# A pairwise-interaction tower on one core: VectorE folds 26 quad groups in place of 15

## What was changed

VectorE also folds more groups. In the second and third piece it folds each third quad group (10 of 28 in each piece) in place of each fourth (7 of 28), and in the first piece, where it folded none, each fourth from the eighth group on (5 groups). The last piece keeps its one fold on VectorE and its 27 on GpSimd. In all VectorE does 26 folds in place of 15, each an addition of 128x1024 values in SBUF, and TensorE sums 11 halves fewer, which is 4 matmuls (8 instructions) for each. Lags and the places of the transposes follow from the same table of folds.

```diff
--- before.py
+++ after.py
@@ -91,6 +91,9 @@
 POOL_FOLDS_FROM = 98
 
 
+DVE_FOLDS_FROM = 8
+
+
 
 FOLDED_BY = {}
 for _piece in range(PIECES):
@@ -98,7 +101,7 @@
         if _kind == "quads":
             if GROUPS * _piece + _g >= POOL_FOLDS_FROM:
                 FOLDED_BY[_piece, _g] = "pool"
-            elif _piece > 0 and _k % 4 == 0:
+            elif _k % 3 == 0 if _piece > 0 else _k % 4 == 0 and _g >= DVE_FOLDS_FROM:
                 FOLDED_BY[_piece, _g] = "dve"
 FOLDS = {engine: [group for group, by in FOLDED_BY.items() if by == engine] for engine in ("dve", "pool")}
```

## The program it belongs to

```python
e = jnp.stack([tbl_0[ids[:, 0]], tbl_1[ids[:, 1]],
...
    tbl_31[ids[:, 31]]], axis=1)                       # [1024, 32, 64]
rows, cols = np.triu_indices(32, k=1)                  # 496 pairs
pij = jnp.einsum('bpe,dpe,bpd->bp', e[:, rows], kernel, e[:, cols])
z = pij @ W.T + b                                      # [1024, 256]
h = jnp.concatenate([z, dense_ctx], axis=1)            # [1024, 272]
h = jnp.maximum(h @ W_top1 + b_top1, 0.0)
h = jnp.maximum(h @ W_top2 + b_top2, 0.0)
y = h @ W_top3
```

## Baseline

| what | value |
|---|---|
| time, median of 3 runs | 444.75 us (444.7 to 445.31) |
| the profiled execution: its own time, its span | 444.44 us, 442.6 us |
| TensorE (PE) busy | 419.3 us, 95% |
| VectorE (DVE) busy | 319.9 us, 72% |
| GpSimd (POOL) busy | 311.4 us, 70% |
| GpSimd, last gather of 256 starts | 328.1 us |
| GpSimd, 27 folds | 329.2 us to 399.3 us |
| TensorE idle for a fold of GpSimd | 0.9 us, once |
| DMA queues, share of 16 engines | 31.8% + 9.7% |

### Its profile

The page is one execution under the profiler, slowest core; times in us unless marked ns, Lnnn a source line. Parts: engine busy times, 40 slices in busy tenths (PEclk is TensorE's granted clock), DMA queues, the critical chain, the costliest instruction groups (busy, mean ns, idle before and its releaser), DMA issues.

```text
span 442.6 us, 9401 instructions
## 1 busy us (share of the span) xinstructions
PE 419.3 (95%) x4012; PEld 281.7 (64%) x4012; DVE 319.9 (72%) x303; ACT 38.8 (9%) x68; POOL 311.4 (70%) x287
## 2 busy tenths in 40 slices
PE   3877899999999899999999999999999999999997
PEld 1555577676777676776766667676776777664442
DVE  1046577778789889898897989899899989970000
ACT  1311011010000000000100010101000000001213
POOL 5777777777777777777777777777789999940000
PEclk9969999999999999999999999999999999999999
DMA  5234454344456454644654555454563354000000
GB/s 164 85 74 147 122 147 133 97 122 122 102 159 173 126 147 124 166 123 131 161 166 106 161 130 165 120 166 122 146 176 106 104 136 125 25 1 1 0 1 0
DMA packets 36349, 50.74 MB, mean 115 GB/s; under 512 B 8370, under 2 KB 15282, under 8 KB 36308
## 3 DMA queue, kind: packets, MB, share of 16 engines
q1 hardware_dynamic: 28116, 41.74, 31.8%
q0 software_dynamic: 8192, 8.40, 9.7%
HBM read 43.82 MB, written 0.00 MB: 99 GB/s over the span
## 4 chain that ended last, share of the span: by engine, by line
PE 80%; POOL 9%; issue 4%; DVE 4%; DMA 1%; SPq 1%; ACT 0%; DVEq 0%; POOLq 0%; ACTq 0%
PE banks L760 46%; PE row_sums L663 18%; POOL gathered L432 7%; PE banks L710 6%; PE banks L637 3%; PE banks L721 3%; PE row_sums L678 2%; DVE products L558 2%; POOL products L439 1%; DMA gathered<-in_tbl,ids_sb 1%; DVE products L527 1%; DVE products L570 1%; DVE products L564 1%; SPq L400 1%; DMA ids_sb<-in_ids 0%
## 5 line engine op out<-in xcount | busy, mean ns | idle before, releaser
L432 POOL DMA_INDIRECT gathered<-in_tbl,ids_sb x256 | 248.3, 970 | 80.3 <-issue 73.1
L558 DVE TENSOR_TENSOR products<-banks,quads_sb 128x1024 f32<-128x1024 f32 x224 | 260.1, 1216 | 55.5 <-PE banks L760 42.3
L760 PE MATMUL banks<-pairs_sb,kernels 64*128 64x256 f32 x2048 | 248.4, 390 | 2.6 <-ACT pairs_sb L456 1.4
L760 PEld LDWEIGHTS banks<-pairs_sb,kernels 64*128 64x128 f32 x2048 | 192.1, 189 | 56.2 <-issue 27.3
L663 PE MATMUL row_sums<-products,quad_selector 128*32 128x256 f32 x1456 | 91.2, 383 | 0.9 <-POOL products L439 0.9
L439 POOL TENSOR_TENSOR products<-products 128x1024 f32<-128x1024 f32 x27 | 62.9, 2363 | 7.3 <-DVE products L558 7.2
L663 PEld LDWEIGHTS row_sums<-products,quad_selector 128*32 128x32 f32 x1456 | 41.1, 109 | 40.4 <-DVE products L558 10.3
L456 ACT ACTIVATE pairs_sb<-banks 128x256 f32<-128x256 f32 (+1 forms) x28 | 18.4, 658 | 187.3 <-PE banks L637 156.5
L637 PE MATMUL banks<-identity_sb,gathered 128*128 128x128 f32 x128 | 20.1, 286 | 9.5 <-DMA gathered<-in_tbl,ids_sb 7.5
L710 PE MATMUL banks<-sums,w_head 128*128 128x512 f32 x64 | 27.9, 594 | 0.0
L637 PEld LDWEIGHTS banks<-identity_sb,gathered 128*128 128x128 f32 x128 | 13.7, 142 | 19.8 <-issue 13.7
(11 more groups left out here) (33 smaller groups left out, 63.8 us busy)
## 6 DMA issues: line engine op xcount, KB each, us to landing
kernels<-in_kernel_stream SPq DMA_DIRECT2D x128, 256.0 KB, 2.7
quads_sb<-pairs_sb SPq DMA_DIRECT2D x96, 64.0 KB
gathered<-in_tbl,ids_sb POOLq DMA_INDIRECT x256, 3.2
quads_sb<-in_w_top SPq DMA_DIRECT2D x1, 512.0 KB, 4.5
quads_sb<-in_w_rows SPq DMA_DIRECT2D x1, 512.0 KB, 5.5
w_top_sb<-in_w_top SPq DMA_DIRECT2D x1, 512.0 KB
ids_sb<-in_ids SPq DMA_DIRECT2D x1, 128.0 KB, 2.1
identity_sb<-in_identity SPq DMA_DIRECT2D x1, 64.0 KB, 4.5
```

Source lines behind the costliest of these rows:

```text
L432: nc.gpsimd.indirect_dma_start(gathered[:, cell // 2, t, cell % 2, EMB * odd:EMB * (odd + 1)], None, tables[field], bass.IndirectOffsetOnA ...
L558: nc.vector.tensor_tensor(quad_products(piece, g)[:, :, i, :, :], inner[:, :, :, :], second.to_broadcast([P, 2, 2, WIDTH]), ALU.mult).then ...
L760: last = matmul(bank_pair(FILL_OF_STEP[k])[:, chunk, WIDTH * i:WIDTH * (i + 1)], kernels[rows, load % KERNEL_SLOTS, at:at + P], pairs_sb[r ...
```

## Measured

The kernel now needs 2.2% more time.

The changed kernel takes 455.1 us (median of 6 runs, 454.18 to 455.46) against 445.01 us before (444.49 to 445.31). The ratio is 1.0221, with a 95% interval from 1.0209 to 1.0233: 10.1 us slower, and outside the range that was given. The profiled execution took 455.40 us with a span of 453.6 us, 10.96 us more than that of before (444.44 us).

What follows compares the result with a forecast made beforehand. The prediction took GpSimd's chain of gathers, then its folds that TensorE awaits in the last piece, as the bound: 444.75 + 4.9 (11 x 0.44 us of lengthened gathers) = 449.6 us. It predicted 449.5 us, range 447.0 to 451.5.

Steps and rivals of the forecast that it cites:

- one mechanism of 4.9 us: Eleven more VectorE folds ahead of the last gather lengthen GpSimd's gathers, shifting its folds, TensorE's wait and the end by 4.9 us.
- 0.44 us for each new fold: Gather time lost per VectorE fold: 6.6 us over all 256 gathers, spread over the 15 old folds.
- Behind that point the last piece is unchanged: After TensorE resumes behind GpSimd's second fold (333.89 us before), the last piece runs as before; an earlier TensorE only waits longer.
- TensorE would arrive sooner: With 11 halves fewer to sum, TensorE reaches its wait for GpSimd's folds in the last piece earlier and waits longer.
- VectorE has the room as it is 72% busy: VectorE can take the eleven further folds, 11 x 1.22 = 13.4 us, being 72% busy.
- the 0.48 us that the prediction reckoned: TensorE's saving for each further fold on VectorE: 8 instructions fewer, about 0.48 us.
- TensorE's time ahead of the wait would not reach the end: TensorE's gain stops at its wait for GpSimd's second fold, since nothing it does earlier makes the gathers end earlier.
- the saving of 5.3 us that the prediction reckoned: TensorE's work saved by 11 further folds on VectorE, 5.3 us in all.
- The prediction's way to the other side, 443.6 us: New folds hardly lengthen gathers, and less TensorE backlog returns GpSimd's 1.2 us of waiting on products; faster given 3%.

## Looking back

### Why the prediction was wrong in size and right in direction

The prediction said 449.5 us (447.0 to 451.5), by one mechanism of 4.9 us: VectorE's eleven further folds make GpSimd's gathers longer. The kernel got 10.1 us slower, 8.1 us of it by this mechanism and 3.0 us by one that the prediction left out, TensorE's clock behind a longer wait.

**The main cause is the one that was named.** GpSimd issues 256 indirect gathers one behind the other before its own folds, and in the last piece TensorE waits for the second of these folds. A gather that starts while VectorE adds two SBUF operands ends late, about 0.82 us behind the addition. With 26 such additions in place of 15 GpSimd came to its folds 8.11 us later (337.27 us in place of 329.16). With the 26 additions replaced by multiplications of the same length with one operand in PSUM, the gathers took 0.944 us each in the mean, none but the first of the kernel above 0.95, the last one started at 321.65 us in place of 336.22, and the kernel took 447.8 us in place of 455.1. With only the five new folds of the first piece GpSimd was 2.9 us later and the kernel 3.7 us slower. Whether the two SBUF operands or the adding makes the difference was not separated.

The Trainium skill, in "SBUF — State Buffer", section "Who interferes with whom", says that VectorE with two SBUF inputs contends with GpSimd's reads over a shared interface, which agrees with the additions being the ones that lengthen gathers. It also gives, as an inference, that such an operation does not hold up the generation of DMA descriptors. That differs from these runs: gathers of 0.944 us rose to as much as 1.93 us beside it, and the measurement decides.

**The size of this term was wrong: 4.9 us expected, 8.1 measured.** The prediction took 0.44 us for each new fold, the mean loss of the 15 old ones, of which three had met no lengthened gather. What one fold costs depends on where in it the next gather starts: that gather ends 0.82 us behind the fold, wherever it started, and without the fold it would have lasted 0.94 us. In the changed kernel 25 of 26 folds lengthened a gather, six of them by 0.9 to 1.0 us; the lengthened gathers lost 13.8 us in all, 0.53 us for each of 26. With the 26 folds in the same places and both halves summed by TensorE it was 0.45 us each. So 11 x 0.44 was too exact: the new folds set other starting points, and the old folds' cost changed as well. Before, the lengthened gathers had lost 6.6 us, so that 13.8 - 6.6 = 7.2 us of the 8.1 us are this; 3 ns on each other gather make 0.7 us, and 0.2 us lie in the pauses between gathers.

**"Behind that point the last piece is unchanged" failed: a term of 3.0 us was missing.** TensorE, at work without a gap before but for 0.87 us, now sat idle for 4.33 and 1.13 us there, its granted clock fell from 1.0 to 0.5, that is 2.4 to 1.2 GHz, and the sums and four steps behind the wait took 7.26 us in place of 4.29. With matmuls of no use put into both waits the clock stayed at 1.0, the stretch took 4.3 us, and the kernel 452.6 us in place of 455.1, with GpSimd's folds starting within 0.3 us of where they did. The prediction treated a longer wait as costing only its length. The Trainium skill, in "TensorE: Matmul & The Clock Gate", section "What's actually happening", has the throttled clock as the default that activity releases; the trace agrees, with 0.5 while TensorE was idle and for some 6 us of work behind it.

**That TensorE would arrive sooner, and that VectorE has the room as it is 72% busy, failed as well, without effect on the end.** The share is a mean over the span. TensorE came to its sums of GpSimd's first fold at 335.44 us (339.77 - 4.33), 3.06 us later than before (332.38). Two of ScalarE's copies of the transposed embeddings stand at the same steps in both kernels and divide the way there; before and after:

```profile
55.86 0.38 ACT L456 ACTIVATE pairs_sb<-banks 128x256 f32<-128x256 f32 x1 [7.94 <-PE banks L637]
133.72 1.03 ACT L456 ACTIVATE pairs_sb<-banks 128x1024 f32<-128x1024 f32 x1 [10.73 <-PE banks L637]
```

```profile
57.74 0.38 ACT L459 ACTIVATE pairs_sb<-banks 128x256 f32<-128x256 f32 x1 [9.58 <-PE banks L640]
133.36 1.02 ACT L459 ACTIVATE pairs_sb<-banks 128x1024 f32<-128x1024 f32 x1 [9.31 <-PE banks L640]
```

By the first copy TensorE is 1.88 us late, ahead of any fold of VectorE. Its clock was low there, behind a wait of 3.49 us for a gather (3.37 us before); windows of TensorE from 46 to 52 us, before and after:

```profile
46.00:52.00 6.00, 5.88 (x66) 1.00 0.15 31
```

```profile
46.00:52.00 6.00, 5.63 (x48) 0.72 0.18 38
```

Between the two copies, in the rest of the first piece, five folds saved 2.2 us (75.62 us in place of 77.86), 0.45 us each, about the 0.48 us that the prediction reckoned. From the second copy to the sums, through the second and third piece, TensorE took 202.08 us (335.44 - 133.36) in place of 198.66 (332.38 - 133.72): 3.4 us longer with six sums fewer. VectorE was 90% busy there before. Where the fold of a piece's last quad group stands two steps ahead of that of the next piece's first, TensorE waited 1.51 us for VectorE and then had a mean granted clock of 0.79 for 8 us, 1.00 before (columns of the window: its length, busy time of TensorE's matmuls, its weight loads, VectorE, ScalarE and GpSimd, granted clock, DMA share, GB/s):

```profile
230.67 1.13 PE L763 MATMUL banks<-pairs_sb,kernels 64*128 64x256 f32 x8 [1.51 <-DVE products L573]
...
232.00:240.00 8.00, 7.96 (x64) 5.21 (x64) 5.98 (x6) 0.00 (x0) 6.10 (x7) 0.79 0.32 80
```

**That TensorE's time ahead of the wait would not reach the end was right:** it came 3.06 us later to its wait than before and was still 4.33 us early. But the saving of 5.3 us that the prediction reckoned was not there to be hidden. With multiplications in place of the folds, so that no gather was lengthened, and without those of the pieces' last groups, the kernel still took 444.8 us, no faster than the kernel before. How much of that real folds would share with these multiplications stays open, as each of them also holds a pair of PSUM banks longer.

The sum, by the profiled executions: 444.44 + 8.11 (GpSimd's folds start later) + 2.97 (low clock behind the longer wait) = 455.52 us, against 455.40 measured. The prediction's way to the other side, 443.6 us, needed new folds that lengthen hardly any gather; the lengthened gathers rose from 12 to 25.

### What to carry to other kernels

Before work moves to an engine with idle time, look at what else that work touches: each addition of two SBUF operands on VectorE cost GpSimd's indirect gathers about half a microsecond, and GpSimd was the engine whose chain set the last piece. Read a mean per event from a few events as a range, since it depends on how two periodic streams meet. When a wait of TensorE grows from 1 to 5 us, as here, count the time of the work behind it at half the clock too (3.0 us here), and judge the room on VectorE in the stretch that gets the work, 90% here, not by its share of the span.

### What the runs showed of the hardware that was not expected

- A multiplication on VectorE with one operand in PSUM leaves a gather at 0.944 us, while an addition with both operands in SBUF lengthens it to as much as 1.93 us: 26 against 26 instructions of 1.216 us, 241.7 us against 256.2 us for all gathers. Only a gather that starts inside the addition is lengthened, and it ends 0.80 to 0.83 us behind the addition wherever it started; one under way before keeps 0.94 or 0.95 us.
- Matmuls of no use made the kernel faster, 452.6 us in place of 455.1, by holding the clock at 2.4 GHz over a wait of 5.5 us in all. With waits of 1.71 and 1.56 us and nothing in them the clock stayed at 1.0 as well in the one execution traced, while 1.56 us behind a filled wait had 3 us at 0.5 after it. Early in the kernel the clock stayed at 1.00 behind a wait of 3.37 us in one trace and stood at 0.50 behind one of 3.34 us in another. The length of one wait did not by itself tell whether the clock would fall.
